# A decoder layer's recurrence: where VectorE waits for old sums, and the order of its sum and kept product

## Chip, cores and metric

One Trainium2 chip, one of its cores. The metric is the device time of the whole kernel in microseconds (us), the median of several executions; less is better. The core has TensorE (PE), VectorE (DVE), ScalarE (ACT), GpSimd (POOL) and SyncE (SP), which each work through a queue of their own in order, and 16 DMA engines.

## What is computed

A post-norm decoder layer on x of shape (32, 256, 256): an RWKV-7 block, a cross attention over 120 context rows, and a mixture of 8 experts with 2 chosen per token, each added to its input and normalised. The change is in the recurrence of the first block, which per batch element and head (16 heads of 16) carries a 16 x 16 state S through 256 steps:

```
def step(S, xs):
    r_t, w_t, k_t, v_t, a_t, b_t = xs
    sa = einsum('bhij,bhj->bhi', S, a_t)
    S = S * exp(w_t)[:, :, None, :] + sa[..., None] * b_t[:, :, None, :] + v_t[..., None] * k_t[:, :, None, :]
    o_t = einsum('bhij,bhj->bhi', S, r_t)
    return (S, o_t)
```

## The kernel before

The kernel runs in stages: `project` (projections, gates, coefficients into DRAM), `scan` (the recurrence), `attend`, `experts`, `finish`. All that follows is in `scan`, where everything is fp32.

**Tiling.** 128 partitions hold 32 batch elements x 4 groups of 4 heads. The rows i of the state are cut into two halves h = 0 and 1; each half's state (128 x 512) lies in a PSUM bank of its own, `state[h]`. Time is cut into blocks of TB = 8 steps, k = 0 to 7. `pairs` runs the 32 blocks as 16 pairs (s = 0, 1 in a pair, r the step in a pair): the first pair and the last are written out, the others are a hardware loop. The state is kept in a scaled form: the decay w is accumulated in the coefficients and multiplied into the state only once per block, in the step k = 0 (the "kept product").

**One step of VectorE** (`steps` at L860), for each half: wait for the state of the half (`s_ok[h]`); product of the state with a into `prod` (L873); product of the state with r of the step before into `r_prod` (L857, through `read` at L875, signals `prod_ok`); where k = 0, the kept product, which scales the state in place (L878, signals `kept_ok`; it waits at L877 for the r product to be finished, as that reads the state); then the sum of `prod` over j into `u` (L881, signals `u_ok`).

**GpSimd** (L830) turns u into the outer product z = u b (L839, signals `z_ok`), and then makes the outer product x = k v of the next step (L818, signals `x_ok`). The order in its queue is z of half 0, x of half 0, z of half 1, x of half 1. In the step k = 4 it also scales coefficients of the next block (L827).

**TensorE** (L923) adds into the state with matmuls against an identity, so that a product is four 64 x 64 pieces, issued as two pairs of instructions. Its order in a step is written out by hand: z of half 1 of the step before, x of half 0, a piece of old sums, z of half 0, x of half 1, another piece of old sums. `add_x` waits for `prod_ok[h]` (the state was read), and where k = 0 for `kept_ok[h]`; `add_z` waits for `z_ok[h]` and then signals `s_ok[h]`. All of these instructions have the line of the helper, L896; their tiles tell them apart (sc_state<-sc_z, sc_state<-sc_x, sc_o_p<-sc_r_prod).

**Old sums.** The output o = S r is summed on TensorE over j = 0 to 15 from `r_prod`, which is a ring of two blocks. The sums over a block run during the next one: j = 0 to 13 in its steps k = 1 to 7, two per step, and j = 14 and 15 in step k = 0 of the block after that. j = 15, the last piece of the step k = 0, signals `o_m`. VectorE must not write the first r product of a block (in step k = 1) into `r_prod` before that, and so waits for `o_m` at L870. In the first pair there is no such wait. ScalarE copies the finished sums out (L964) and stores them; SyncE loads the next coefficients once `prod_ok[1]` of a step k = 0 has come.

Of the kernel before, what the change touches and what calls it, by code (L numbers as in the profile page):

```python
# [18 lines left out]
ALU = mybir.AluOpType  # L19
ACT = mybir.ActivationFunctionType  # L20
AX = mybir.AxisListType

P = 128
B, T, C, H, D = 32, 256, 256, 16, 16
# [4 lines left out]
HQ = H // Q  # L29
# [687 lines left out]
def scan(nc, d, ident, nident, coef_d, o_d, w13, s_w13, loads, s_params):  # L717
# [3 lines left out]
    with ctx:  # L721
        def sb(name, shape, dt=F32):
            return ctx.enter_context(nc.sbuf_tensor(name, shape, dt))

        def sem(name):
            return nc.alloc_semaphore(name)

        def both(name):
            return [sem(f"c_{name}{h}") for h in range(2)]
# [12 lines left out]
        prod = sb("sc_prod", [P, 2, W])  # L742
        r_prod = sb("sc_r_prod", [P, 2, D, TB, 2, GH])
        u = sb("sc_u", [P, HQ, 2, IH])
# [4 lines left out]
        a_ok, prod_ok, u_ok, kept_ok, z_ok, x0_ok, x_ok, x_in, s_ok = (  # L749
            both(n) for n in "a prod u kept z x0 x x_in s".split())  # L750
        prep_ok, o_m, o_ok, passed = sem("c_prep"), sem("c_o_m"), sem("c_o"), sem("c_passed")
# [6 lines left out]
        def slot(r, n):  # L758

            return (r % RING) * NC4 + n  # L760
# [5 lines left out]
        def wide(ap):  # L766
            return ap.rearrange("p (h i j) -> p h i j", h=HQ, i=IH)

        def by_j(ap, h=HQ):

            return ap.rearrange("p (h j) -> p h j", h=h).unsqueeze(2).broadcast_to([P, h, IH, D])
# [5 lines left out]
        def pairs(eng, body):  # L777

            body(0, True, False)
            with eng.Fori(1, NBK // 2 - 1) as i:  # L780
                body(i, False, False)
            body(NBK // 2 - 1, False, True)

        def at(eng, value):
            return value if isinstance(value, int) else eng.snap(value)

        with nc.Block() as block:
            @block.sync
            def _(sp):
                def load(row, s):  # L790
                    sp.dma_start(coef[:, s * TB * NC4:(s + 1) * TB * NC4].rearrange("p (t n) g -> p t (n g)", t=TB),
                                 coef_v[:, bass.ds(row, TB)]).then_inc(ld[s], 16)
                    for half in range(2):
                        there, here = slice((1 - half) * HP, (2 - half) * HP), slice(half * HP, (half + 1) * HP)
                        sp.dma_start(kv[here, s * TB * NKV:(s + 1) * TB * NKV].rearrange("p (t n) g -> p t (n g)", t=TB),
                                     kv_v[there, bass.ds(row, TB)]).then_inc(ld[s], 16)

                def others(i):
                    sp.dma_start(w13[:, bass.ds(i * (2 * MD), 2 * MD)], w13_v[bass.ds(i * P, P)]).then_inc(s_w13, 16)

                for s in range(2):
                    load(s * TB, s)
                others(0)
                for dst, src in loads:
                    sp.dma_start(dst, src, allow_slow_non_contiguous=True).then_inc(s_params, 16)
                with sp.Fori(1, NBK // 2) as i:
                    for s in range(2):
                        row = sp.snap(i * RING + s * TB)
                        done = sp.snap(row - TB)
                        sp.wait_ge(prod_ok[1], done)  # L810
                        load(row, s)
                    others(i)
# [39 lines left out]
            @block.vector  # L852
            def _(dve):
                def read(r, h):

                    at_r = coef[:, slot(r, R_)].rearrange("p (h j) -> p j h", h=HQ).unsqueeze(3).broadcast_to([P, D, HQ, IH])
                    return dve.tensor_tensor(r_prod[:, r // TB, :, r % TB, h].rearrange("p j (h i) -> p j h i", h=HQ),  # L857
                                             state[h][:].rearrange("p (h i j) -> p j h i", h=HQ, i=IH), at_r, ALU.mult)

                def steps(i, first, last):  # L860
                    for s in range(2):
                        for k in range(TB):
                            r = s * TB + k
                            if first and r == 0:
                                continue
                            t = at(dve, i * RING + r)
                            if k == 0:
                                dve.wait_ge(prep_ok, at(dve, i * 2 + s))
                            if k == 1 and not first:
                                dve.wait_ge(o_m, at(dve, i * 2 + s - 1))  # L870
                            for h in range(2):
                                dve.wait_ge(s_ok[h], t)
                                dve.tensor_tensor(wide(prod[:, h]), wide(state[h][:]), by_j(coef[:, slot(r, A_)]),  # L873
                                                  ALU.mult).then_inc(a_ok[h], 1)
                                read((r - 1) % RING, h).then_inc(prod_ok[h], 1)  # L875
                                if k == 0:
                                    dve.wait_ge(prod_ok[h], t)  # L877
                                    dve.tensor_tensor(wide(state[h][:]), wide(state[h][:]), by_j(coef[:, slot(r, W_)]),  # L878
                                                      ALU.mult).then_inc(kept_ok[h], 1)
                                dve.wait_ge(a_ok[h], t)  # L880
                                dve.tensor_reduce(u[:, :, h], prod[:, h].rearrange("p (h i j) -> p h i j", h=HQ, j=D),  # L881
                                                  AX.X, ALU.add).then_inc(u_ok[h], 1)

                pairs(dve, steps)
                for h in range(2):
                    dve.wait_ge(s_ok[h], T)
                    read((T - 1) % RING, h).then_inc(prod_ok[h], 1)
# [1074 lines left out]
```

## Time and profile before

| | us |
|---|---|
| median of 3 timed runs | 3327.34 (3322.1 to 3328.66) |
| the profiled execution | 3318.48 |
| its span in the profile | 3316.6 |
| kept products (L878), the first and the last | 514.0 and 1598.1 |
| TensorE busy | 2947.1 (89%) |
| VectorE busy | 2332.5 (70%) |
| GpSimd busy | 1949.2 (59%) |
| ScalarE busy | 976.1 (29%) |

The busy shares are means over all stages. The recurrence fills about a third of the span, and the change touches that alone, so it is read by stretch and by step. The start times in the timeline count from the start of the span. A VectorE instruction's start may lie a little ahead of the end of the one before it; distances between starts are what adds up. The ends of matmuls are modelled.

### The profile page before, as it was taken

To read this page: it belongs to the slowest core of one execution; us is meant where nothing else is said; L and a number is where in the kernel's file an instruction comes from. 1 tells how busy PE (TensorE), PEld (TensorE's weight loads), DVE (VectorE), ACT (ScalarE), POOL (GpSimd) and SP (SyncE) were. 2 spreads that over 40 slices of the span, in tenths; PEclk is the share of its full clock that TensorE was granted. 3 is DMA by queue.
4 is the path that set the end of the run, shared out by engine and by line. 5 is a ranking of instruction groups with operands and counts; after the bars stand their busy time and mean duration, and the time that the engine had idled before them with its cause. 6 is when DMAs were issued, how large, how long until landed. Compare 5 with 4: busy or idle time off the path is not lost. (4 is left out here: it accounts for less than half of the span.)

```text
span 3316.6 us, 55744 instructions
## 1 busy us (share of the span) xinstructions
PE 2947.1 (89%) x16342; PEld 1650.9 (50%) x16343; DVE 2332.5 (70%) x4582; ACT 976.1 (29%) x2134; POOL 1949.2 (59%) x1967
## 2 busy tenths in 40 slices
PE   7999968888888888888779999999869999999991
PEld 6888842222222222222256666666536666666661
DVE  5888868888888888888669999999833222322236
ACT  5888840000000000000046666666511111111111
POOL 4656669999999999999644655556422222222220
PEclk9999989999999999999989999999979999999996
DMA  3555551221121122122033333333222222222236
GB/s 114 179 179 171 171 189 48 57 68 51 51 79 51 51 68 55 51 54 75 23 100 119 107 102 95 106 117 113 75 75 46 44 45 45 46 44 45 46 46 209
DMA packets 310643, 282.68 MB, mean 85 GB/s; under 512 B 72512, under 2 KB 292160, under 8 KB 310592
## 3 DMA queue, kind: packets, MB, share of 16 engines
q1 hardware_dynamic: 263104, 222.13, 23.1%
q0 software_dynamic: 25728, 34.75, 6.1%
q10 hardware_dynamic: 21760, 25.17, 2.3%
q8 instruction: 26, 0.43, 0.1%
q14 instruction: 25, 0.20, 0.0%
HBM read 153.64 MB, written 128.33 MB: 85 GB/s over the span
## 5 line engine op out<-in xcount | busy, mean ns | idle before, releaser
L896 PE MATMUL sc_state<-sc_z,nident 64*64 64x512 f32 x2040 | 548.6, 607 | 147.8 <-POOL sc_z L839 127.5
L839 POOL TENSOR_TENSOR sc_z<-sc_u,sc_coef 128x512 f32<-128x512 f32 x510 | 538.5, 1056 | 92.6 <-DVE sc_u L881 92.6
L896 PE MATMUL sc_state<-sc_x,ident 64*64 64x512 f32 x2048 | 553.0, 610 | 26.4 <-POOL sc_x L818 20.7
L1817 POOL DMA_INDIRECT x_d<-e_y,e_to x136 | 212.1, 1559 | 598.8 <-ACT e_y L1798 577.0
L818 POOL TENSOR_TENSOR sc_x<-sc_kv 128x512 f32<-128x512 f32 x512 | 540.2, 1055 | 12.1 <-DMA sc_kv<-coef_d 12.1
L896 PE MATMUL sc_o_p<-sc_r_prod,ident 64*64 64x512 f32 x2048 | 540.1, 592 | 0.0
L873 DVE TENSOR_TENSOR sc_prod<-sc_state,sc_coef 128x512 f32<-128x512 f32 x510 | 352.2, 691 | 165.2 <-PE sc_state L896 113.0
L896 PEld LDWEIGHTS sc_state<-sc_z,nident 64*64 64x64 f32 x2040 | 114.0, 131 | 583.5 <-issue 583.5
L1832 DVE COPY e_h_t<-e_ht_p 128x512 f32<-128x512 f32 x136 | 94.1, 692 | 418.4 <-PE e_ht_p L1763 418.4
L964 ACT COPY sc_o<-sc_o_p 128x256 f32<-128x256 f32 x64 | 20.7, 375 | 1167.2 <-PE sc_o_p L896 1167.2
L857 DVE TENSOR_TENSOR sc_r_prod<-sc_state,sc_coef 128x512 f32<-128x512 f32 x512 | 348.5, 681 | 1.7 <-PE sc_state L896 1.7
L881 DVE TENSOR_REDUCE sc_u<-sc_prod 128x32 f32<-128x512 f32 x510 | 344.4, 675 | 0.0
L1755 PE MATMUL e_gate_p<-w,e_x_t 128*128 x544 | 257.6, 596 | 1.8 <-DVE e_x_t L1827 1.8
L1770 PE MATMUL e_y_p<-w,e_h_t 128*128 x1088 | 257.5, 380 | 0.9 <-DVE e_h_t L1832 0.9
L1755 PE MATMUL e_up_p<-w,e_x_t 128*128 x544 | 257.3, 596 | 0.0
L1644 POOL TENSOR_TENSOR k_own<-k_t,own 128x480 f32<-128x480 f32 x64 | 75.6, 1201 | 294.3 <-DVE k_t L1523 256.0
L896 PEld LDWEIGHTS sc_o_p<-sc_r_prod,ident 64*64 64x64 f32 x2048 | 159.1, 132 | 103.8 <-issue 97.1
L1770 PEld LDWEIGHTS e_y_p<-w,e_h_t 128*128 128x128 f32 x1088 | 196.4, 190 | 22.6 <-issue 1.7
L1798 ACT ACTIVATE e_y<-e_y_p,e_to 128x256 f32<-128x256 f32 x136 | 64.3, 473 | 486.4 <-PE e_y_p L1770 479.4
L896 PEld LDWEIGHTS sc_state<-sc_x,ident 64*64 64x64 f32 x2048 | 114.9, 131 | 165.0 <-issue 130.7
L1839 DVE TENSOR_TENSOR e_h<-e_up_p,e_h 128x512 f32<-128x512 f32 x136 | 94.1, 692 | 144.0 <-PE e_up_p L1755 144.0
L1312 ACT ACTIVATE pr<-pr 128x960 f32<-128x960 f32 x128 | 128.5, 1004 | 158.1 <-DVE pr L1484 155.5
(243 smaller groups left out, 5274.0 us busy)
## 6 DMA issues: line engine op xcount, KB each, us to landing
coef_d<-coef SPq DMA_DIRECT2D x64, 768.0 KB, 4.4
sc_coef<-coef_d SPq DMA_DIRECT2D x32, 1024.0 KB, 5.7
e_x<-xs_d SPq DMA_DIRECT2D x136, 128.0 KB, 2.0
sc_kv<-coef_d SPq DMA_DIRECT2D x64, 256.0 KB, 6.6
bg_in<-bg_d SPq DMA_DIRECT2D x32, 512.0 KB, 3.9
m_send_row<-x_d SPq DMA_DIRECT2D x64, 256.0 KB
x_in<-in_x_dram SPq DMA_DIRECT2D x32, 256.0 KB, 5.2
bg_d<-gate SPq DMA_DIRECT2D x64, 128.0 KB, 1.7
```

What stands on the lines that cost most here:

```text
L818: ins = pool.tensor_tensor(wide(x[:, r % 2, h]), by_i(kv[:, kv_slot(r, V_)].rearrange("p (h f i) -> p h f i", h=HQ, f=2)[:, :, h]), by_j(k ...
L839: pool.tensor_tensor(wide(z[:, h]), by_i(u[:, :, h]), by_j(coef[:, slot(r, B_)]), ALU.mult).then_inc(z_ok[h], 1)
L857: return dve.tensor_tensor(r_prod[:, r // TB, :, r % TB, h].rearrange("p j (h i) -> p j h i", h=HQ), state[h][:].rearrange("p (h i j) -> p ...
L873: dve.tensor_tensor(wide(prod[:, h]), wide(state[h][:]), by_j(coef[:, slot(r, A_)]), ALU.mult).then_inc(a_ok[h], 1)
L881: dve.tensor_reduce(u[:, :, h], prod[:, h].rearrange("p (h i j) -> p h i j", h=HQ, j=D), AX.X, ALU.add).then_inc(u_ok[h], 1)
L896: last = pe.matmul(dst[to * HP:(to + 1) * HP], weights[rows, row * HP:(row + 1) * HP], src[rows], start=start, stop=stop, skip_group_check ...
L1312: act.activation(pr[:, t, f], pr[:, t, f], ACT.Exp).then_inc(S["ex"], 1)
L1755: last = pe.matmul(bank[:], x_t[:, s, c], w13[:, bass.ds(e * (CC * 2 * MD) + (c * 2 + half) * MD, MD)], start=c == 0, stop=c == CC - 1)
L1770: last = pe.matmul(y_p[s][:, 0:C], h_t[:, s, m], w2[:, bass.ds(e * MC + m, 1)].rearrange("p o n -> p (o n)"), start=m == 0, stop=m == MC - 1)
L1817: pool.indirect_dma_start(x2_d, bass.IndirectOffsetOnAxis(to[:, m, 0:1], 0), y[:, s], None, compute_op=ALU.add).then_inc(added, 16)
L1832: dve.tensor_copy(h_t[:, s], ht_p[:]).then_inc(ht_ok, 1)
L1839: dve.tensor_tensor(h[:, s], up_p[s][:], h[:, s], ALU.mult).then_inc(h_ok, 1)
```

## The change

Two edits in `steps` of VectorE. The wait for `o_m` in the step k = 1 moves from ahead of both halves to between the product with a and the r product of half 0. And in the step k = 0 the sum for u stands ahead of the kept product, in both halves. In the other steps the order of instructions is as before. Nothing changes on other engines.

```diff
@@ -866,20 +866,20 @@
                             t = at(dve, i * RING + r)
                             if k == 0:
                                 dve.wait_ge(prep_ok, at(dve, i * 2 + s))
-                            if k == 1 and not first:
-                                dve.wait_ge(o_m, at(dve, i * 2 + s - 1))
                             for h in range(2):
                                 dve.wait_ge(s_ok[h], t)
                                 dve.tensor_tensor(wide(prod[:, h]), wide(state[h][:]), by_j(coef[:, slot(r, A_)]),
                                                   ALU.mult).then_inc(a_ok[h], 1)
+                                if k == 1 and h == 0 and not first:
+                                    dve.wait_ge(o_m, at(dve, i * 2 + s - 1))
                                 read((r - 1) % RING, h).then_inc(prod_ok[h], 1)
+                                dve.wait_ge(a_ok[h], t)
+                                dve.tensor_reduce(u[:, :, h], prod[:, h].rearrange("p (h i j) -> p h i j", h=HQ, j=D),
+                                                  AX.X, ALU.add).then_inc(u_ok[h], 1)
                                 if k == 0:
                                     dve.wait_ge(prod_ok[h], t)
                                     dve.tensor_tensor(wide(state[h][:]), wide(state[h][:]), by_j(coef[:, slot(r, W_)]),
                                                       ALU.mult).then_inc(kept_ok[h], 1)
-                                dve.wait_ge(a_ok[h], t)
-                                dve.tensor_reduce(u[:, :, h], prod[:, h].rearrange("p (h i j) -> p h i j", h=HQ, j=D),
-                                                  AX.X, ALU.add).then_inc(u_ok[h], 1)
```

## Rows read from the trace of the kernel before

**Rows 1.** Busy time by stretch (count), granted clock, DMA share, GB/s
```profile
core 0: us, PE busy (x) PEld busy (x) DVE busy (x) ACT busy (x) POOL busy (x), PEclk, DMA share, GB/s
1000.00:1100.00 100.00, 86.73 (x534) 28.42 (x528) 86.71 (x139) 1.94 (x6) 91.71 (x92) 1.00 0.22 58
```

**Rows 2.** Waits of VectorE, whole span: total us, times, longest us
```profile
DVE sc_prod L873 <- PE sc_o_p L896: 24.8, 30, 0.9
```

**Rows 3.** Timeline, half 0 in an ordinary step: start, duration, engine, line
```profile
1012.82 0.69 DVE L873 TENSOR_TENSOR sc_prod<-sc_state,sc_coef 128x512 f32<-128x512 f32 x1 [0.37 <-PE sc_state L896]
...
1014.03 0.68 DVE L881 TENSOR_REDUCE sc_u<-sc_prod 128x32 f32<-128x512 f32 x1
...
1014.78 1.06 POOL L839 TENSOR_TENSOR sc_z<-sc_u,sc_coef 128x512 f32<-128x512 f32 x1 [0.17 <-DVE sc_u L881]
...
1015.99 0.65 PE L896 MATMUL sc_state<-sc_z,nident 64*64 64x512 f32 x2 [0.31 <-POOL sc_z L839]
...
1016.44 0.62 PE L896 MATMUL sc_state<-sc_z,nident 64*64 64x512 f32 x2
```

**Rows 4.** Timeline, VectorE at the end of a block (k = 0, 1)
```profile
1017.10 0.69 DVE L873 TENSOR_TENSOR sc_prod<-sc_state,sc_coef 128x512 f32<-128x512 f32 x1 [0.37 <-PE sc_state L896]
1017.71 0.68 DVE L857 TENSOR_TENSOR sc_r_prod<-sc_state,sc_coef 128x512 f32<-128x512 f32 x1
...
1018.42 0.70 DVE L878 TENSOR_TENSOR sc_state<-sc_state,sc_coef 128x512 f32<-128x512 f32 x1
1019.03 0.68 DVE L881 TENSOR_REDUCE sc_u<-sc_prod 128x32 f32<-128x512 f32 x1
...
1019.62 0.68 DVE L873 TENSOR_TENSOR sc_prod<-sc_state,sc_coef 128x512 f32<-128x512 f32 x1
...
1020.22 0.68 DVE L857 TENSOR_TENSOR sc_r_prod<-sc_state,sc_coef 128x512 f32<-128x512 f32 x1
...
1020.94 0.70 DVE L878 TENSOR_TENSOR sc_state<-sc_state,sc_coef 128x512 f32<-128x512 f32 x1
...
1021.55 0.68 DVE L881 TENSOR_REDUCE sc_u<-sc_prod 128x32 f32<-128x512 f32 x1
...
1023.05 0.69 DVE L873 TENSOR_TENSOR sc_prod<-sc_state,sc_coef 128x512 f32<-128x512 f32 x1 [0.83 <-PE sc_o_p L896]
...
1023.66 0.68 DVE L857 TENSOR_TENSOR sc_r_prod<-sc_state,sc_coef 128x512 f32<-128x512 f32 x1
...
1027.32 0.69 DVE L873 TENSOR_TENSOR sc_prod<-sc_state,sc_coef 128x512 f32<-128x512 f32 x1 [0.61 <-PE sc_state L896]
```

**Rows 5.** Timeline, TensorE at the end of the same block
```profile
1019.27 0.65 PE L896 MATMUL sc_state<-sc_x,ident 64*64 64x512 f32 x2 [0.18 <-DVE sc_state L878]
...
1019.72 0.62 PE L896 MATMUL sc_state<-sc_x,ident 64*64 64x512 f32 x2
...
1020.99 1.08 PE L896 MATMUL sc_state<-sc_z,nident 64*64 64x512 f32 x4 [0.63 <-POOL sc_z L839]
...
1021.74 0.65 PE L896 MATMUL sc_state<-sc_x,ident 64*64 64x512 f32 x2
...
1021.87 0.63 PE L896 MATMUL sc_o_p<-sc_r_prod,ident 64*64 64x512 f32 x2
...
1022.30 0.62 PE L896 MATMUL sc_o_p<-sc_r_prod,ident 64*64 64x512 f32 x2
...
1024.48 0.65 PE L896 MATMUL sc_state<-sc_x,ident 64*64 64x512 f32 x2
...
1024.98 0.59 PE L896 MATMUL sc_o_p<-sc_r_prod,ident 64*64 64x512 f32 x2
```

**Rows 6.** Timeline, GpSimd at the end of the same block
```profile
1023.31 1.05 POOL L818 TENSOR_TENSOR sc_x<-sc_kv 128x512 f32<-128x512 f32 x1
...
1025.01 1.06 POOL L839 TENSOR_TENSOR sc_z<-sc_u,sc_coef 128x512 f32<-128x512 f32 x1 [0.64 <-DVE sc_u L881]
```

**Rows 7.** Timeline, VectorE, block end without the wait (k = 0, k = 2)
```profile
512.64 0.69 DVE L873 TENSOR_TENSOR sc_prod<-sc_state,sc_coef 128x512 f32<-128x512 f32 x1 [0.44 <-PE sc_state L896]
...
522.18 0.69 DVE L873 TENSOR_TENSOR sc_prod<-sc_state,sc_coef 128x512 f32<-128x512 f32 x1
```

## Prediction

> **What bounds the kernel now.** I read four views, in this order. First the busy times by stretch: in the recurrence (functions under `scan`) TensorE runs at a granted clock of 1.00, its full 2.4 GHz level, with GpSimd at 92%, VectorE and TensorE at 87% [rows 1]. No engine is full, so the question is what each waits for. Second the waits of VectorE: the product with a (L873) waited 30 times for TensorE's old sums, 24.8 us in total, 0.83 us each [rows 2]. These are the first sums wait of each block of 8 steps, which the change moves.
>
> Third, an ordinary step in the timeline [rows 3]. Half 0 goes round a loop: product with a at 1012.82, sum for u ends at 1014.71, GpSimd's z starts at 1014.78, TensorE adds z from 1015.99 in two pairs 0.45 us apart, the next product with a starts at 1017.10. The round is 4.28 us. Half 1 goes round the same loop about 2 us later. The loop is a chain of latencies; every shift of half 0 at the end of a block stays until the end of the recurrence, because each later step adds the same 4.28.
>
> Fourth, the end of a block [rows 4 to 6]. With k = 0 the step that starts at 1017.10 and k = 1 the next one, half 0's product with a comes at 1023.05 (5.95 later) and then at 1027.32 (4.27 later). So a block's first step costs 1.67 us over an ordinary one, and that is what the change can touch. The chain that ends last there is: VectorE product with a 1017.10, r product 1017.71, kept product 1018.42, sum 1019.03, then half 1: 1019.62, 1020.22, 1020.94, 1021.55 [rows 4]; half 1's kept product ends at 1021.64; TensorE adds x of half 1 at 1021.74 and, behind it in its queue, the last sixteenth of the old sums, which starts at 1021.87 and ends at 1022.92 [rows 5]; VectorE goes on 0.13 later, at 1023.05. The wait for those sums stands before the product with a, though only the r product (L857), which writes `r_prod`, needs it.
>
> **The change, part by part.** I lay the new order on the same clock, from 1017.10.
>
> The *sum ahead of the kept product*. It adds and removes no instruction: 8 per block's first step on VectorE before and after. What changes is spacing. A VectorE instruction here starts 0.59 to 0.61 after the one before it (1019.03 to 1019.62, 1019.62 to 1020.22), but the kept product starts 0.71 or 0.72 after the r product (1017.71 to 1018.42, 1020.22 to 1020.94) [rows 4], because it waits for the end of the instruction right in front of it. With the sum between them that wait is over in time, and the sum itself waits for a product two instructions back, as in every ordinary step, where product, r product and sum take 1.21 from first to last start. So the new starts are: 1017.71 r product, 1018.31 sum, 1018.91 kept, 1019.52 product of half 1, 1020.12 r product, 1020.72 sum, 1021.32 kept, which ends at 1022.02. I take 0.11 saved per half; the bounds are 0.00 (the kept product pays its 0.11 wherever it stands) and 0.12.
>
> The Trainium skill, VectorE: DVE Perf Modes, section The DRAIN you can't avoid, says of a chain of VectorE copies that a semaphore after each costs nothing extra. This trace does not agree for the kept product: 0.71 against 0.60 [rows 4]. By that rule both orders would have one spacing throughout and the gain below would be 0.09 a block instead of 0.31.
>
> *What is late because of it.* Both kept products now end one sum later, less the saved gaps. Half 0's ends at 1019.61 instead of 1019.12; TensorE's x of half 0 waits for it and starts 0.15 later at 1019.76 instead of 1019.27 [rows 5]. Queued behind x are a piece of the sums and z of half 0. The piece takes two pairs of 0.45, so z starts at 1020.67 at the earliest; GpSimd has it ready long before, since the sum of half 0 ends 0.72 earlier. z needs 1.08 [rows 5], so the state of half 0 is there at 1021.75, before VectorE has started its last instruction of the step. Cost on the path: nothing; the cover is VectorE's own work until 1021.93, and behind that the sums wait. Half 1's kept product ends at 1022.02 instead of 1021.64, 0.38 later. That is on the path, for the last piece of the old sums stands behind x of half 1: x at 1022.12 (0.10 after the kept product, as before).
>
> *TensorE's last piece.* Before, it started 0.13 after x (1021.87 against 1021.74), since z of half 0 had begun only at 1020.99 and held its part of the array until then; from x's start to its end it was 1.18. Now z starts 0.32 earlier and is out of the way, and the case is that of the next step, where x starts at 1024.48 and the last pair of the sums at 1024.98 with 0.59, so 1.09 [rows 5]. I take 1.09; bounds 1.09 and 1.18. The old sums end at 1023.21.
>
> *The wait at the r product.* The product with a of half 0 now starts behind the kept product at 1021.93 instead of 1023.05, 1.12 earlier. Behind the moved wait stand the r product, the sum for u of half 0 and all of half 1 on VectorE; GpSimd's z and TensorE's x of half 0 wait for these. The r product starts 0.13 after 1023.21, at 1023.34 instead of 1023.66; the sum starts at 1023.94 and ends at 1024.62, and z of half 0 starts at 1024.70. Before, it started at 1025.01 [rows 6]. GpSimd is free: half 1's x, which ended at 1024.36 before [rows 6], comes earlier, as half 1's sum ends at 1021.40 instead of 1022.23. So of the 0.61 that taking the wait off one product would bring (1023.05 to 1023.66), the later kept product takes back 0.38, and 0.09 comes from TensorE: 0.61 - 0.38 + 0.09 = 0.32, by the starts above 0.31.
>
> Half 1 does not spoil it. Its z would be ready by 1022.6 on GpSimd, TensorE takes it behind the last piece at about 1023.0 and ends near 1024.1; VectorE wants it at 1024.54. SyncE's loads wait for half 1's r product of the block's first step, which moves 0.10 earlier; ScalarE's copy of the sums moves 0.3 later with nobody waiting for it before the next block.
>
> **Sum.** 30 waits [rows 2] x 0.31 = 9.3 us. One more block end, in the first loop body, has no such wait: there half 0 needs 9.54 us for two steps (512.64 to 522.18) against 10.22 in the others [rows 7]; its gain, from earlier sums, is at most about 0.4. Together 9.7 us. The profiled execution took 3318.5 us, so 3308.8 for it. It lies 8.9 us under the median of the three timed runs, 3327.3, and outside their 6.5 us spread, so I subtract from the median: **3317.6 us**. By the bounds above a block gains between 0.31 - 0.22 - 0.09 = 0.00 and 0.31 + 0.02 = 0.33, so the whole 0 to 10.3 us.
>
> **Rivals.**
> A, *the gain is given back*: the kept product pays its gap in the new place too, or a late kept product costs TensorE one pair more. With both gaps unsaved (0.22 a block) 0.09 is left: 30 x 0.09 = 2.7 us, 3324.6. For it: three of the five numbers in the chain are tenths of a microsecond read off one block. Against it: the ordinary step, whose sum also waits on an instruction two back and shows no gap [rows 3, 4].
>
> B, *the whole of the product's time is won*: the old sums do not come later than today, because TensorE has room once z of half 0 is earlier. Then 30 x 0.61 = 18.3 us, 3309.0. For it: the block end without the wait is 0.68 shorter [rows 7], so the room exists behind it. Against it: x of half 1 waits for the kept product and the last piece stands behind it [rows 5].
>
> C, *slower*: TensorE's clock. Before x of half 0 TensorE stood idle for 0.18 us and will now stand 0.49 longer, 0.67, at every block end. If the grant fell to 1.2 GHz there, x and the last piece of sums would take about 2.0 instead of 1.09, and the wait at the r product would end 0.9 later: 0.6 lost a block, 18 us, 3345. It decides once more than 0.31 is added between half 1's kept product and the end of the old sums. Against it: TensorE stood 0.63 before z in this step already, at a clock of 1.00 [rows 1, 5].
>
> D, *nothing moves*: half 0 is set by something that the trace hides behind the sums wait, such as half 1's chain. Then within 1 us of 3327.3. The trace speaks against it: the product with a starts 0.13 after the sums end.
>
> **Chances.** Forecast (gain 7 to 12 us) 0.55; A 0.20; B 0.10; C 0.06; D 0.09. About 0.2% of this time, 6.7 us or 0.22 us a block, is what a measurement can tell from no change. Part of the forecast's case can be measured under that bound, so faster 0.60, same 0.33, slower 0.07. The range for 8 in 10 takes in B's 3309, the upper bound of A and D, and the spread of the timed runs above it: 3308 to 3330.
>
> **What the changed profile would show.** If right: the wait for the old sums stands in front of L857, 30 times, about 0.8 us each (from 1022.53, when the r product could start, to 1023.34), and no longer at L873; from k = 0 to k = 1 half 0's product with a takes 4.8 and then 5.1, together 9.9 instead of 10.22; the kept product starts 0.60 after the sum; the last piece of sums starts within 0.02 of x of half 1. A gap of 0.7 before the kept product means A. A sums end at 1022.9 on this clock means B. A granted clock under 1.00 in the middle of the recurrence means C. The forecast falls if the waits at L857 are over 1.1 us, for then the kept product's delay outweighs the move.

## The result and the profile after

| | before | changed |
|---|---|---|
| median, us (6 runs each) | 3323.9 (3320.8 to 3328.7) | 3313.3 (3308.5 to 3318.8) |
| ratio, 95% interval | | 0.9968 (0.9957 to 0.9980) |
| span of the profiled execution | 3316.6 | 3316.8 |
| recurrence, first to last r product | 1149.5 | 1137.7 |

The changed kernel is 10.6 us faster (6.6 to 14.3 by the interval); 9.7 had been forecast. The forecast time was 3317.6 us and 3313.3 came; 3.4 of the 4.3 us between them is the kernel before, whose median over six runs is 3323.9 and not the 3327.3 of its first three. The two profiled spans are alike all the same, so they must be read by stage. The view of the line of the r product (L857) gives the count, the shortest, median and longest duration in ns, and the first and the last start. Before:

```profile
L857 DVE TENSOR_TENSOR sc_r_prod<-sc_state,sc_coef x512: 678/681/692, 482.7 to 1632.2; 128x512 f32<-128x512 f32 x171
```

Changed:

```profile
L857 DVE TENSOR_TENSOR sc_r_prod<-sc_state,sc_coef x512: 678/681/693, 485.4 to 1623.1; 128x512 f32<-128x512 f32 x171
```

The recurrence is 11.8 us shorter (1137.7 against 1149.5). What stands ahead of it took 2.7 us more (485.4 against 482.7). What stands behind it took 1693.7 us here (3316.8 - 1623.1) against 1684.4, and it took 1683.8 in a second profile of the same changed kernel (E1 below). The stages after the recurrence differ from execution to execution by up to 11 us over all kernels profiled here (1682.8 to 1693.7), the recurrence of the changed kernel, which was profiled twice, by 0.6. In this kernel the recurrence's own length is the sharper measure of the change.

The timeline of VectorE at a block's end in the changed kernel, from the step k = 0; it answers to [rows 4]. The bracket at a line's end gives how long the engine stood idle before it, and what released it:

```profile
1014.58 0.69 DVE L871 TENSOR_TENSOR sc_prod<-sc_state,sc_coef 128x512 f32<-128x512 f32 x1 [0.36 <-PE sc_state L896]
1015.19 0.68 DVE L857 TENSOR_TENSOR sc_r_prod<-sc_state,sc_coef 128x512 f32<-128x512 f32 x1
1015.79 0.68 DVE L877 TENSOR_REDUCE sc_u<-sc_prod 128x32 f32<-128x512 f32 x1
1016.38 0.69 DVE L881 TENSOR_TENSOR sc_state<-sc_state,sc_coef 128x512 f32<-128x512 f32 x1
1016.98 0.68 DVE L871 TENSOR_TENSOR sc_prod<-sc_state,sc_coef 128x512 f32<-128x512 f32 x1
...
1018.77 0.69 DVE L881 TENSOR_TENSOR sc_state<-sc_state,sc_coef 128x512 f32<-128x512 f32 x1
1019.51 0.69 DVE L871 TENSOR_TENSOR sc_prod<-sc_state,sc_coef 128x512 f32<-128x512 f32 x1
1020.73 0.69 DVE L857 TENSOR_TENSOR sc_r_prod<-sc_state,sc_coef 128x512 f32<-128x512 f32 x1 [0.53 <-PE sc_o_p L896]
...
1021.93 0.68 DVE L871 TENSOR_TENSOR sc_prod<-sc_state,sc_coef 128x512 f32<-128x512 f32 x1
...
1024.41 0.69 DVE L871 TENSOR_TENSOR sc_prod<-sc_state,sc_coef 128x512 f32<-128x512 f32 x1 [0.61 <-PE sc_state L896]
...
1050.27 0.69 DVE L871 TENSOR_TENSOR sc_prod<-sc_state,sc_coef 128x512 f32<-128x512 f32 x1 [0.36 <-PE sc_state L896]
```

The kept product (now L881) starts 0.59 behind the sum, without the gap of 0.71 of before. The wait for the old sums stands in front of the r product. Half 0's products with a (now L871) lie 4.93 and 4.90 apart, together 9.83 instead of 10.22, and the next block begins 35.69 after this one. Before, the next block's first product came 36.07 after the one of [rows 4]:

```profile
1053.17 0.69 DVE L873 TENSOR_TENSOR sc_prod<-sc_state,sc_coef 128x512 f32<-128x512 f32 x1 [0.37 <-PE sc_state L896]
```

In the hardware loop all blocks of either kernel agree with these two lengths within 0.02 us; the last two, in the pair that is written out, are up to 0.08 off. At the one block end without the wait, in the first pair, half 0 needs 9.16 us for two steps instead of the 9.54 of [rows 7]. TensorE and GpSimd of the same block end, which answer to [rows 5, 6]:

```profile
1016.54 1.06 POOL L839 TENSOR_TENSOR sc_z<-sc_u,sc_coef 128x512 f32<-128x512 f32 x1 [0.17 <-DVE sc_u L877]
...
1017.22 0.65 PE L896 MATMUL sc_state<-sc_x,ident 64*64 64x512 f32 x2 [0.64 <-DVE sc_state L881]
...
1017.67 0.62 PE L896 MATMUL sc_state<-sc_x,ident 64*64 64x512 f32 x2
1017.71 0.60 PE L896 MATMUL sc_o_p<-sc_r_prod,ident 64*64 64x512 f32 x2
...
1018.40 1.07 PE L896 MATMUL sc_state<-sc_z,nident 64*64 64x512 f32 x4
...
1019.56 0.65 PE L896 MATMUL sc_state<-sc_x,ident 64*64 64x512 f32 x2
...
1020.05 0.60 PE L896 MATMUL sc_o_p<-sc_r_prod,ident 64*64 64x512 f32 x2
...
1020.74 1.07 PE L896 MATMUL sc_state<-sc_z,nident 64*64 64x512 f32 x4
...
1022.09 1.06 POOL L839 TENSOR_TENSOR sc_z<-sc_u,sc_coef 128x512 f32<-128x512 f32 x1 [1.09 <-DVE sc_u L877]
```

GpSimd's z of k = 1 starts 7.51 after the block's first product with a, instead of 7.91. The waits, and the busy times by stretch with the granted clock behind GpSimd's share (they answer to [rows 1, 2]):

```profile
DVE sc_r_prod L857 <- PE sc_o_p L896: 15.7, 30, 0.6
```

```profile
1000.00:1100.00 100.00, 87.77 (x540) 28.93 (x540) 87.31 (x141) 1.94 (x6) 92.93 (x94) 1.00 0.23 60
```

24.8 us of waiting at the product with a became 15.7 us at the r product, again 30 times, and the granted clock stayed at 1.00, the 2.4 GHz level. Each of these waits is 0.53 in the bracket, which counts from the end of the product with a, and 0.61 from the time at which the r product could have started.

### The profile page after: what moved, and what is told of

Its sections match the earlier page's. It is cut to its first block and busy times, and to the rows that moved or that the text cites. A ratio compares the mean times of both kernels' runs of the same rounds, so it can differ in the third digit from the quotient of the medians.

```text
span 3316.8 us, 55742 instructions
## 1 busy us (share of the span) xinstructions
PE 2950.3 (89%) x16342; PEld 1646.2 (50%) x16343; DVE 2337.0 (70%) x4582; ACT 977.1 (29%) x2134; POOL 1949.7 (59%) x1967
## 5 line engine op out<-in xcount | busy, mean ns | idle before, releaser
L871 DVE TENSOR_TENSOR sc_prod<-sc_state,sc_coef 128x512 f32<-128x512 f32 x510 | 352.0, 690 | 143.9 <-PE sc_state L896 117.7
L857 DVE TENSOR_TENSOR sc_r_prod<-sc_state,sc_coef 128x512 f32<-128x512 f32 x512 | 348.8, 681 | 17.4 <-PE sc_o_p L896 15.7
```

## The experiments

Theory T is the chain of the prediction: the old sums end behind x of half 1 on TensorE, which waits for half 1's kept product. The table has what each gave; "block" is the distance of two blocks' first products with a, in the hardware loop, "recurrence" as above.

| | ratio to before (95%) | median, us | recurrence, us | block, us |
|---|---|---|---|---|
| before | | 3319.9, 3319.6 | 1149.5 | 36.07 |
| E1 changed | 0.9969 (0.9957 to 0.9981) | 3309.3 | 1137.1 | 35.68 |
| E2 wait moved alone | 0.9965 (0.9952 to 0.9979) | 3306.8 | 1135.7 | 35.61 |
| E3 order alone | 1.0030 (1.0018 to 1.0041) | 3328.5 | 1157.8 | 36.37 |
| E4 sum first in half 0 alone | 0.9948 (0.9934 to 0.9961) | 3302.0 | 1131.7 | 35.48 |
| E5 changed, early pieces | 0.9939 (0.9925 to 0.9952) | 3301.9 | 1128.3 | 35.36 |
| E6 before, early pieces | 0.9955 (0.9941 to 0.9968) | 3306.2 | 1135.5 | 35.61 |
| E7 E4 with early pieces | 0.9952 (0.9938 to 0.9965) | 3305.8 | 1131.7 | 35.47 |

E1 to E4 shared one chip and its runs of the kernel before, E5 to E7 another set.

### E1: the changed kernel again

> The changed kernel once more, beside the variants of this call. From its profile the recurrence, first product with a to last r product, is about 12 us shorter than before (about 0.40 us at each of 30 block ends). If the whole-kernel gain comes from there, the ratio to the kernel before is again about 0.9965, 11 to 12 us, and the recurrence's length is within 1 us of the first profile's, while the rest of the span may differ between executions. If the gain were luck of the rest of the kernel, the ratio would scatter around 1.000.

The same gain, and a recurrence within 0.6 us of the first profile's, with the rest at 1683.8. The gain comes from the block ends: 0.39 x 30 is 11.7 us, and the first block, which has no wait, is 0.24 shorter. That makes 11.9 of the 12.4 us.

```profile
L857 DVE TENSOR_TENSOR sc_r_prod<-sc_state,sc_coef x512: 678/680/693, 486.1 to 1623.2; 128x512 f32<-128x512 f32 x171
```

### E2: only the wait moved

```diff
-                            if k == 1 and not first:
-                                dve.wait_ge(o_m, at(dve, i * 2 + s - 1))
...
+                                if k == 1 and h == 0 and not first:
+                                    dve.wait_ge(o_m, at(dve, i * 2 + s - 1))
                                 read((r - 1) % RING, h).then_inc(prod_ok[h], 1)
```

> Only the wait for the old sums is moved; the kept product stays ahead of the sum. Theory T (a chain: the last piece of the old sums stands on TensorE behind x of half 1, which waits for half 1's kept product): the kept product ends as early as before, so the move keeps its whole worth: the r product of half 0 starts 5.88 us after the product with a of k = 0 instead of 6.56, and z of half 0 comes 0.6 to 0.7 earlier per block; 30 x 0.63 is 19 us, about 3305 against 3324. Rival R1 (the order of sum and kept product is idle, the wait is all): the same as the changed kernel, 11 us. Rival R2 (the order is what gained, the wait is idle): within 2 us of the kernel before.

The recurrence is 13.8 us shorter, more than in the changed kernel, so R2 falls, and by the recurrence's length R1 too, though the whole-kernel intervals can't tell the two kernels apart; but it is not 19. Timeline of E2, VectorE with TensorE's last piece and ScalarE's copy:

```profile
1012.19 0.69 DVE L871 TENSOR_TENSOR sc_prod<-sc_state,sc_coef 128x512 f32<-128x512 f32 x1 [0.36 <-PE sc_state L896]
...
1017.23 0.68 DVE L871 TENSOR_TENSOR sc_prod<-sc_state,sc_coef 128x512 f32<-128x512 f32 x1
...
1017.39 0.62 PE L896 MATMUL sc_o_p<-sc_r_prod,ident 64*64 64x512 f32 x2
...
1018.05 0.65 ACT L964 COPY sc_o<-sc_o_p 128x256 f32<-128x256 f32 x2 [34.88 <-PE sc_o_p L896]
1018.05 0.69 DVE L857 TENSOR_TENSOR sc_r_prod<-sc_state,sc_coef 128x512 f32<-128x512 f32 x1
...
1019.70 0.69 DVE L871 TENSOR_TENSOR sc_prod<-sc_state,sc_coef 128x512 f32<-128x512 f32 x1 [0.37 <-PE sc_state L896]
...
1021.73 0.69 DVE L871 TENSOR_TENSOR sc_prod<-sc_state,sc_coef 128x512 f32<-128x512 f32 x1
1023.98 0.69 DVE L871 TENSOR_TENSOR sc_prod<-sc_state,sc_coef 128x512 f32<-128x512 f32 x1 [0.37 <-PE sc_state L896]
```

The r product starts at 5.86 (5.88 expected) and half 0 reaches k = 2 at 9.54, 0.68 sooner than before: the chain was read rightly. But VectorE now waits for half 1, whose product with a comes 2.25 after half 0's (1021.73 to 1023.98) and no longer 2.03. Half 1 leads. Half 0 cannot keep its lead of 0.22: in the step in which GpSimd scales coefficients, its distance is 4.69 instead of 4.47, and the two are 2.03 apart again. So 0.68 - 0.22 = 0.46 stays. The expectation had followed half 0 alone, and the prediction too, where it says that every shift of half 0 at the end of a block stays until the end of the recurrence. In the changed kernel it does (0.39 at k = 2, 0.39 a block), for there half 1's product with a comes 0.40 earlier too (7.35 after the block's first instead of 7.75). Here half 1 comes only 0.24 earlier (7.51), and the shift does not stay whole.

### E3: only the order changed

```diff
+                            if k == 1 and not first:
+                                dve.wait_ge(o_m, at(dve, i * 2 + s - 1))
...
-                                if k == 1 and h == 0 and not first:
-                                    dve.wait_ge(o_m, at(dve, i * 2 + s - 1))
```

(against the changed kernel)

> Only the order of sum and kept product is changed; the wait for the old sums stands ahead of the product with a, as before. Theory T: half 1's kept product ends 0.34 later (4.88 instead of 4.54 us after the product with a of k = 0), the old sums end about 0.25 later, and everything behind the wait with them: slower by 30 x 0.26, 8 us, about 3332. R1: no change. R2: faster by 10 us or more.

Slower, by 8.3 us of recurrence, as theory T has it; R1 and R2 both fall. Timeline of E3, with the block's first product, TensorE's last piece, and ScalarE's copy and VectorE's next product, which both wait for that piece:

```profile
1023.88 0.69 DVE L873 TENSOR_TENSOR sc_prod<-sc_state,sc_coef 128x512 f32<-128x512 f32 x1 [0.37 <-PE sc_state L896]
...
1029.34 0.60 PE L896 MATMUL sc_o_p<-sc_r_prod,ident 64*64 64x512 f32 x2
1030.02 0.65 ACT L964 COPY sc_o<-sc_o_p 128x256 f32<-128x256 f32 x2 [35.64 <-PE sc_o_p L896]
...
1030.11 0.69 DVE L873 TENSOR_TENSOR sc_prod<-sc_state,sc_coef 128x512 f32<-128x512 f32 x1 [1.36 <-PE sc_o_p L896]
```

The product with a of k = 1 comes 6.23 after the block's first, instead of 5.95. The later kept product makes the sums later, and with the wait in its old place everything stands behind them. The second part of the change is a loss by itself. The parts do not add up: 13.8 won and 8.3 lost would leave 5.5, and the changed kernel won 11.8. With the wait in its old place the order costs 0.30 a block (36.37 against 36.07); with the wait moved it costs 0.07 (35.68 against 35.61). At k = 2 it costs half 0 0.29 there too (9.83 against 9.54), but in E2 0.22 of that was lead which half 0 could not keep.

### E4: sum first in half 0 alone

```diff
+                                if k == 0 and h == 1:
+                                    dve.wait_ge(prod_ok[h], t)
+                                    dve.tensor_tensor(wide(state[h][:]), wide(state[h][:]), by_j(coef[:, slot(r, W_)]),
+                                                      ALU.mult).then_inc(kept_ok[h], 1)
                                 dve.wait_ge(a_ok[h], t)
...
-                                if k == 0:
+                                if k == 0 and h == 0:
```

(against the changed kernel)

> The wait moved as in the change; the sum ahead of the kept product in half 0 alone, in half 1 the kept product first as before. Theory T: half 1's kept product ends at 4.41 us after the product with a of k = 0 instead of 4.88, so the old sums are done at 5.76 instead of 6.07, TensorE's z of half 0 being in front of their last piece until 4.7; z of half 0 comes 0.3 earlier than in the changed kernel and 0.70 earlier than before; 30 x 0.70 is 21 us, about 3303. R1: 11 us as the changed kernel. R2: half of the changed kernel's gain, 5 us.

Two blocks' first products with a in E4:

```profile
1045.94 0.69 DVE L871 TENSOR_TENSOR sc_prod<-sc_state,sc_coef 128x512 f32<-128x512 f32 x1 [0.37 <-PE sc_state L900]
...
1081.43 0.69 DVE L871 TENSOR_TENSOR sc_prod<-sc_state,sc_coef 128x512 f32<-128x512 f32 x1 [0.37 <-PE sc_state L900]
```

A block takes 35.48 or 35.49, 0.20 less than the changed kernel's: it is half 1's late kept product that costs there. 17.8 us of recurrence against the 21 expected; half 1 leads here too: half 0 wins 0.76 up to k = 2 and gives 0.17 back in the scaling step (4.64 instead of 4.47), which leaves 0.59. By its block E4 is also faster than E2 (35.61); its whole-kernel interval still touches that of the changed kernel (E1).

### E5: the pieces of old sums ahead in TensorE's queue

```diff
+                            if sums and k == 0:
+                                sum_r(summed, sums[0])
                             add_x(0, t, i, s, k)
                             if sums:
-                                sum_r(summed, sums[0])
+                                sum_r(summed, sums[1 if k == 0 else 0])
                             add_z(0, t)
                             add_x(1, t, i, s, k)
-                            if sums:
+                            if sums and k > 0:
                                 sum_r(summed, sums[1])
```

> The changed kernel, and on TensorE the two pieces of old sums of the step k = 0 (j = 14, 15) moved ahead in its queue: one ahead of x of half 0, one behind it, none behind x of half 1. They need nothing of this step. Theory T: the old sums no longer depend on half 1's kept product, the wait at the r product disappears, and half 0's product with a of k = 1 stays at 4.93 us. Then half 1 leads: its z waits for the end of its x, which waits for its kept product (ends 4.88), so its product with a of k = 1 comes at about 7.27 instead of 7.35; with the usual distance of 2.03 between halves a block takes 35.4 us instead of 35.68; 30 x 0.68 against 36.07 is 20 us, about 3300. Rival R3 (VectorE's own queue at the block end is the bound, not the sums): the block stays at 35.68 and the time at that of the changed kernel.

Timeline of E5 at a block's end:

```profile
1008.54 0.69 DVE L871 TENSOR_TENSOR sc_prod<-sc_state,sc_coef 128x512 f32<-128x512 f32 x1 [0.37 <-PE sc_state L896]
...
1010.33 1.05 PE L896 MATMUL sc_o_p<-sc_r_prod,ident 64*64 64x512 f32 x4
...
1012.34 0.65 ACT L966 COPY sc_o<-sc_o_p 128x256 f32<-128x256 f32 x2 [34.45 <-PE sc_o_p L896]
...
1013.46 0.69 DVE L871 TENSOR_TENSOR sc_prod<-sc_state,sc_coef 128x512 f32<-128x512 f32 x1
...
1014.07 0.68 DVE L857 TENSOR_TENSOR sc_r_prod<-sc_state,sc_coef 128x512 f32<-128x512 f32 x1
...
1015.80 0.69 DVE L871 TENSOR_TENSOR sc_prod<-sc_state,sc_coef 128x512 f32<-128x512 f32 x1 [0.46 <-PE sc_state L896]
...
1043.89 0.69 DVE L871 TENSOR_TENSOR sc_prod<-sc_state,sc_coef 128x512 f32<-128x512 f32 x1 [0.37 <-PE sc_state L896]
...
1079.25 0.69 DVE L871 TENSOR_TENSOR sc_prod<-sc_state,sc_coef 128x512 f32<-128x512 f32 x1 [0.36 <-PE sc_state L896]
```

The first piece fills the time in which TensorE stood idle before x of half 0. The copy of the finished sums starts at 1012.34, 1.7 before the r product, and the wait is gone. The block is 35.36 (1043.89 to 1079.25; 35.4 expected), with half 1's product with a at 7.26 after the block's first (1008.54 to 1015.80; 7.27 expected). R3 falls. One step of the expectation held in every other block only: in the block shown the product with a of k = 1 comes 4.92 after the first, but in the blocks between it comes at 5.08 to 5.21, since TensorE's z of half 0 is later there. The block is as long in both, as half 1 sets it. By its block and its recurrence this is the fastest kernel here: 21.2 us less recurrence, and a ratio of 0.9939, though that interval overlaps E4's.

### E6: early pieces in the kernel before

The edit of E5, made to the kernel before.

> The kernel before with only the two pieces moved ahead in TensorE's queue; VectorE waits ahead of the product with a, kept product first. Theory T: the old sums are done before VectorE asks, so it does not matter where the wait stands: as the kernel in which only the wait was moved, a block of 35.6 us instead of 36.07, 30 x 0.46, 14 us. If instead the sums are late for another reason than their place behind x of half 1 (their own length, the start of VectorE after a wait), the block stays within 0.1 of 36.07.

Timeline of E6, the first product of two blocks and, between them, GpSimd's queue:

```profile
1014.38 0.69 DVE L873 TENSOR_TENSOR sc_prod<-sc_state,sc_coef 128x512 f32<-128x512 f32 x1 [0.37 <-PE sc_state L896]
...
1020.58 1.06 POOL L818 TENSOR_TENSOR sc_x<-sc_kv 128x512 f32<-128x512 f32 x1
1020.61 0.67 DVE L881 TENSOR_REDUCE sc_u<-sc_prod 128x32 f32<-128x512 f32 x1
...
1021.60 1.06 POOL L839 TENSOR_TENSOR sc_z<-sc_u,sc_coef 128x512 f32<-128x512 f32 x1
...
1049.98 0.69 DVE L873 TENSOR_TENSOR sc_prod<-sc_state,sc_coef 128x512 f32<-128x512 f32 x1 [0.37 <-PE sc_state L896]
```

A block of 35.60 or 35.61, as E2. Moving the wait on VectorE and moving the awaited work on TensorE have the same worth when done alone: after either, half 1 sets the block. In E2 the r product still waits 0.22 for the sums, and in E6 not at all, yet half 0 reaches k = 2 at 9.53 or 9.54 in both. The rows show why: half 0's u of k = 1 is ready at 1021.28, but GpSimd first has to finish x of half 1 (from 1020.58, 1.06 long), which stands behind half 1's late z, and takes half 0's z at 1021.60, 7.22 after the block's first product. In E2 the two limits fall together, so the 9.54 there does not by itself show that the sums set it.

### E7: E4 with early pieces

> Pieces moved ahead in TensorE's queue, the wait at the r product, the sum first in half 0 alone. Theory T: with the sums out of the way half 1's z is set by GpSimd (sum of half 1 ends at 5.00, z from 5.08, on TensorE from 6.28), the product with a of half 1 in k = 1 comes at 7.39: a block of 35.5 us, as with the pieces in their old place (35.48), and 0.1 more than with the sum first in both halves. So the order that was worse with late sums is the better one with early sums. Rival: the kept product's place matters by itself, and this one is again the faster by 0.2 a block.

Timeline of E7, VectorE in a step k = 0, and the next block's first product:

```profile
1009.44 0.69 DVE L871 TENSOR_TENSOR sc_prod<-sc_state,sc_coef 128x512 f32<-128x512 f32 x1 [0.37 <-PE sc_state L900]
...
1010.65 0.68 DVE L881 TENSOR_REDUCE sc_u<-sc_prod 128x32 f32<-128x512 f32 x1
1011.24 0.69 DVE L885 TENSOR_TENSOR sc_state<-sc_state,sc_coef 128x512 f32<-128x512 f32 x1
...
1012.44 0.68 DVE L857 TENSOR_TENSOR sc_r_prod<-sc_state,sc_coef 128x512 f32<-128x512 f32 x1
1013.15 0.70 DVE L878 TENSOR_TENSOR sc_state<-sc_state,sc_coef 128x512 f32<-128x512 f32 x1
...
1044.91 0.69 DVE L871 TENSOR_TENSOR sc_prod<-sc_state,sc_coef 128x512 f32<-128x512 f32 x1 [0.37 <-PE sc_state L900]
```

A block of 35.47, 0.11 more than E5 and as E4. With late sums the kept product first in half 1 is better (35.48 against 35.68), with early sums the sum first (35.36 against 35.47). Which order is better depends on who is waiting for what stands behind it, as theory T says; the kept product's place has no fixed worth of its own. With early sums the whole order of the change is worth 0.25 a block (E5 against E6, 35.36 and 35.61), the same order that cost 0.30 in E3. The whole-kernel intervals of E5 and E7 overlap, so this verdict rests on the blocks, which repeat within 0.02 us in the hardware loop.

## Why the prediction was right, point by point

*The chain and where the wait stands.* Right: the r product waits for the old sums 30 times, and it starts 6.15 after the block's first product instead of 6.56. That 0.41 is, within 0.02, what a block gains (0.39). E2, E3 and E5 show the chain: take the wait away from the product, make the kept product late, or take the piece out from behind x, and the block moves by what the chain gives.

*The kept product's gap.* Right. It starts 0.59 or 0.60 behind the sum instead of 0.71 behind the r product. The bound 0.00 is out. E7 has both spacings in one step: 0.59 behind the sum in half 0 (1010.65 to 1011.24), 0.71 behind the r product in half 1 (1012.44 to 1013.15). That it is the wait on the instruction in front that takes the 0.12, and not the pair of operations, is the likely reading; no run separates the two.

*The size.* 0.31 a block had been worked out, 0.39 came (9.3 against 11.7 us over 30 blocks). That is above the upper bound of 0.33, and the 11.8 us of the recurrence above the 10.3 given for the whole; that the timed medians differ by 10.6, close to the 9.7, is within their noise and no proof of the sum. The term that was mis-sized is the start of VectorE after the sums, taken at 0.13 from [rows 4, 5]: the r product starts 0.08 after them (1020.05 + 0.60 to 1020.73). Another 0.04 is the kept product's end, 4.88 after the first product where 4.92 was worked out. TensorE's last piece took 1.09 from x's start, as taken. The block end without the wait gained 0.38 over two steps where at most about 0.4 had been put, but the block as a whole only 0.23.

*Half 0's z on TensorE.* This step failed. It was put at 3.57 after the block's first product (1020.67), by the room in the array, and came at 3.82. `add_z` waits for `x_in`, the end of x of the same half: z starts 0.73 after the second pair of x (1017.67 to 1018.40), though GpSimd's z had ended at 1017.60. So the product with a of k = 1 came at 4.93, not 4.83. What was wrong is the reason by which z had been placed: not the room in the array holds it back, but the wait for x. It cost nothing, since the r product behind it waited until 6.15; together with the sums' earlier end it made that wait 0.61 (from 1020.12, when the r product could have started) and not 0.81.

*Half 1.* Its z had been given 0.4 to spare. 0.1 was left: z ran from 1020.74 to 1021.81 and the product started at 1021.93. It too has to wait for its own half's x, which stands behind the kept product, and in E5, where the sums are gone, half 1 sets the block at the 7.27 worked out from that wait.

*Priced, but its consequence not drawn:* that the second part works against the first. The sum gave back 0.38 of the 0.61 for the later kept product and went on; it did not ask what the order buys for that. While the sums are late, the order wins 0.13 a block in half 0 (E4 against E2, 35.48 and 35.61) and loses 0.20 in half 1 (the changed kernel against E4), so E2 and E4 are both faster than the changed kernel by their blocks.

*The rivals.* A (2.7 us) and B (18.3 us) missed the mechanism's size on either side. The Trainium skill, VectorE: DVE Perf Modes, section The DRAIN you can't avoid, has it for a chain of copies that a semaphore costs nothing extra. Carried over to this kernel, that would have left 0.09 a block. The kept product does not agree: it starts 0.71 after the instruction in front where it waits for that one, and 0.59 where it doesn't. C is out: the granted clock stayed at 1.00 although TensorE stood 0.64 before x of half 0. D is out, as both the change and E3 move the block. What D named, half 1's chain, is real all the same: it sets the block as soon as the sums are out of the way (E2, E5, E6).

## What to carry to other kernels

Place a wait at the instruction that needs it, but look also at what the awaited work is queued behind: the sums needed nothing of their step, and moving them 2.4 us up in TensorE's queue was worth as much as moving the wait. Where a loop has two halves in flight, follow both through the next steps before pricing a gain; the half that is not late today takes over after a few tenths (E2: 0.68 won, 0.46 kept). And test the parts of a change alone: here one part was worth 14 us, the other cost 8, together they gained 12, and the right third edit turned the second into a gain.

## What the runs showed of the hardware

How soon VectorE starts after the last piece of the old sums depends on where the wait for them stands. The figures are from the modelled end of the piece to the start of the instruction behind the wait, and hold within 0.01 for nearly all of the 30 waits in each kernel. With the kept product first it is 0.13 where the wait stands ahead of the product with a, with the wait for the state between them, long satisfied (1022.92 to 1023.05, [rows 4, 5]), and 0.04 where it stands directly before the r product (1017.39 + 0.62 to 1018.05, E2). With the sum first it is 0.17 (1029.34 + 0.60 to 1030.11, E3) and 0.08 (1020.05 + 0.60 to 1020.73, changed). In either order the old place takes 0.09 more. That the second wait is what takes the 0.09 is read from these two pairs, not tried by itself, and the instruction behind the wait is another one in each pair too. ScalarE's copy, which waits for the same piece, is no steady mark for this: in E2 it starts with the r product in the block shown, and 0.07 or 0.08 after it in about half of the others.
